# Four conditioned sequence layers on eight cores: one redesign of every stage, with the order of the work kept

## The chip, the cores and the metric

The kernel runs as one program on the 8 cores of one Trainium2 chip. The batch of 16 is divided, two sequences to a core, and the cores exchange nothing. The metric is the device time in microseconds of the slowest core; the time before is the median of three runs.

## The reference

x is [16, 256, 256] (batch, tokens, width D), cond is [16, 256], and an int32 mask is [16, 256, 256, 11]. Four layers follow one another, all in fp32:

```
L0: mod = cond @ Wm + bm -> shift_a, scale_a, gate_a, shift_ff, scale_ff, gate_ff
    y = y + gate_a * s5(ln(y) * (1 + scale_a) + shift_a)          # a scan over 64 complex states
    scale_c, shift_c = split(cond @ Wc + bc)
    y = y + gate_ff * (gelu_tanh(mod_ff(ln(y)) @ W1 + b1) @ W2 + b2)      # hidden 1024
L1: q = cond where the row of v is not all zero;  sf = [v, q] @ W_self.T + b_self
    out = sf + sum over 2 directions of (softmax over 20 keys, 16 heads, of masked scores with
          label bias) @ values @ Wout + bout;   v = v + relu(out)
L2: emb = silu(cond) @ ada_w + ada_b -> shift, scale, gate for two MLPs (hidden 256, exact gelu; 512, tanh gelu)
    x = x + gate_msa * mlp(mod(ln(x)));  x = x + gate_mlp * mlp(mod(ln(x)))
L3: film = cond @ film_w + b;  x = x + attention(film1(rms(x))) @ proj_w + proj_b    # one head of 256
    x = x + gelu(film2(rms(x)) @ mlp_w1 + mlp_b1) @ mlp_w2 + mlp_b2        # hidden 1024
```

The s5 layer is `xs[l] = Lam_bar * xs[l-1] + B_bar u[l]` and `2 Re(C xs) + D_diag * u`, with `Lam_bar = exp(Lam * exp(log_step))`.

## The kernel before

A core holds its two sequences (b = 0, 1) as X, four tiles of 128 tokens by 256. The stages run in the order s5, ff0, gat (the graph attention), ssm, ff2, att, ff3. Within a stage sequence 0 goes ahead of sequence 1, and the stages of the two interleave. The order of the work is written out by hand: each of the five engines has a list of calls at the end of its block, runs it in order, and waits on counting semaphores. SyncE's list is the order of the loads.

Large products are made of fp32r parts. An operand is split into hi (rounded) and lo (the rest); three products (hi hi, lo hi, hi lo) are summed in PSUM. Weights come in 15 pieces of up to [128, 1024] through the ring `w_ring` of 3: `piece_hi` (L617) rounds a piece on ScalarE, `piece_lo` (L453) takes the rest on GpSimd, and only that frees the place in the ring.

A normalized stage goes: `norm_stats` and `norm_rows` on VectorE with `inv_stds` (L460) on GpSimd between them, `transposes` (L830) into XT (PSUM banks 0 and 1), `input_hi` (into h_hi) and `input_full` (into hT) on ScalarE (L636), `input_lo` (L1538, hT minus h_hi) on VectorE. `up_hi` and `up_lo` (L948, L955) fill one of four hidden banks per pair of 128 hidden rows. `hidden` (L652) writes the GELU into gT; `hidden_hi` (L1544) casts it to g_hi on VectorE; `split_hidden` (L342) takes g_lo, on GpSimd for the most part. `down_hi` and `down_lo` (L967, L975) sum into the OUT banks, and `gated` (L1552) and `residual` (L1561) update X.

The conditioning vectors are made as columns: `mods` multiplies each [128, 128] block of a weight matrix with cond, two columns wide (L804). Gates are needed along the free axis, so `gate_rows` makes two rows of 512, which go to DRAM and come back spread over 128 partitions (`gates`). The biases behind the down products are multiplied with the gates and added to X on GpSimd (`gate_bias_product`, L485, and `add_bias`, L500) once xn has been read; `bout` is added on VectorE. The s5 stage makes its cosines on VectorE and its sines on GpSimd (L469, L471) from two tables of 16 angles, rotates the input products, scans (L1582), and multiplies back (zs on VectorE, zc on GpSimd, L475).

## Time and profile before

| what | value |
|---|---|
| median of 3 runs | 214.23 us (212.91 to 214.47) |
| span of the profiled execution, slowest core (core 3) | 210.2 us |
| spans of the 8 cores | 203.4 to 210.2 us |
| profiled execution outside the span, taken from the median | 4.0 us |
| busy in the span: TensorE, VectorE, GpSimd, ScalarE | 176.7, 156.9, 99.4, 85.4 us |
| chain that ended last: TensorE, VectorE, DMA, issue, ScalarE | 51, 31, 7, 4, 3 % |

The profiler takes one execution and gives its span, from the first to the last instruction; the device time of that very execution isn't in the profile, so the difference to the median stands for what lies around the span. The busy time of an engine over the whole span says little here, since the stages have different limits; the rows below are cut by stage.

### The profile page before, as it was taken

To read this page: it belongs to the slowest core of one execution; us is meant where nothing else is said; L and a number is where in the kernel's file an instruction comes from. 1 tells how busy PE (TensorE), PEld (TensorE's weight loads), DVE (VectorE), ACT (ScalarE), POOL (GpSimd) and SP (SyncE) were. 2 spreads that over 40 slices of the span, in tenths; PEclk is the share of its full clock that TensorE was granted. 3 is DMA by queue.
4 is the path that set the end of the run, shared out by engine and by line. 5 is a ranking of instruction groups with operands and counts; after the bars stand their busy time and mean duration, and the time that the engine had idled before them with its cause. 6 is when DMAs were issued, how large, how long until landed. Compare 5 with 4: busy or idle time off the path is not lost.

```text
span 210.2 us, 3181 instructions; the slowest of 8 cores (203.4 to 210.2 us)
## 1 busy us (share of the span) xinstructions
PE 176.7 (84%) x1140; PEld 162.7 (77%) x1140; DVE 156.9 (75%) x359; ACT 85.4 (41%) x167; POOL 99.4 (47%) x85
## 2 busy tenths in 40 slices
PE   0294999689998997987999998489779797999995
PEld 0252899369997996986998997378669796999994
DVE  2839899968999659599896668976778479596420
ACT  2424231054763422415143376277233944772400
POOL 5104929431996992324234354732352605175830
PEclk9998599969888886888888868867888888888888
DMA  5899969319703009531100000200000000000011
GB/s 121 237 301 335 326 180 340 119 18 214 270 2 100 3 0 300 202 103 51 49 0 3 0 0 2 98 5 0 0 0 3 2 0 0 3 0 0 3 50 50
DMA packets 6335, 18.34 MB, mean 87 GB/s; under 512 B 936, under 2 KB 1960, under 8 KB 5936
## 3 DMA queue, kind: packets, MB, share of 16 engines
q1 hardware_dynamic: 6320, 18.15, 28.5%
q8 instruction: 9, 0.15, 0.3%
q14 instruction: 6, 0.05, 0.1%
HBM read 17.61 MB, written 0.53 MB: 86 GB/s over the span
## 4 chain that ended last, share of the span: by engine, by line
PE 51%; DVE 31%; DMA 7%; issue 4%; ACT 3%; SPq 2%; DVEq 0%; ACTq 0%
PE bank L804 9%; PE bank L948 7%; PE bank L967 7%; DMA wmod_r<-in_wmod_r 7%; PE bank L817 6%; DVE g_hi L1544 5%; PE bank L975 4%; DVE X L1561 4%; PE bank L820 4%; DVE xn L1334 3%; PE bank L1090 3%; DVE xn L1333 3%; PE bank L955 3%; SPq L352 2%; ACT gT L652 2%
## 5 line engine op out<-in xcount | busy, mean ns | idle before, releaser
L460 POOL TENSOR_TENSOR rstd<-var_eps,half_neg 128x2 f32<-128x2 f32 x12 | 8.8, 731 | 57.6 <-DVE var_eps L1333 31.4
L453 POOL TENSOR_TENSOR w_lo_ff<-w_ring,w_hi_ff 128x1024 fp32r<-128x1024 f32 x10 | 24.5, 2461 | 9.8 <-ACT w_hi_ff L617 9.8
L342 POOL TENSOR_TENSOR g_lo<-gT,g_hi 128x512 fp32r<-128x512 f32 x18 | 24.6, 1383 | 9.1 <-DVE g_hi L1544 9.1
L652 ACT ACTIVATE gT<-bank,cols 128x256 f32<-128x256 f32 x44 | 18.0, 472 | 22.6 <-PE bank L955 22.5
L967 PE MATMUL bank<-w_hi_ff,g_hi 128*128 128x256 f32 x80 | 23.0, 317 | 1.1 <-DVE g_hi L1544 1.0
L948 PE MATMUL bank<-h_hi,w_hi_ff 128*128 128x256 f32 x80 | 22.6, 312 | 0.9 <-ACT h_hi L636 0.9
L948 PE MATMUL bank<-h_hi,w_lo_ff 128*128 128x256 f32 x80 | 22.4, 309 | 0.0
L967 PE MATMUL bank<-w_lo_ff,g_hi 128*128 128x256 f32 x80 | 22.0, 303 | 0.0
L1544 DVE CAST g_hi<-gT 128x512 fp32r<-128x512 f32 x22 | 15.0, 699 | 9.4 <-ACT gT L652 9.3
L967 PEld LDWEIGHTS bank<-w_hi_ff,g_hi 128*128 128x128 f32 x80 | 17.5, 219 | 1.7 <-DVE g_hi L1544 1.7
L948 PEld LDWEIGHTS bank<-h_hi,w_hi_ff 128*128 128x128 f32 x80 | 17.8, 222 | 1.1 <-issue 1.1
L636 ACT ACTIVATE h_hi<-bank,MH,MS 128x256 fp32r<-128x256 f32 x20 | 10.2, 562 | 19.0 <-PE bank L830 18.9
L948 PEld LDWEIGHTS bank<-h_hi,w_lo_ff 128*128 128x128 f32 x80 | 17.9, 223 | 0.0
L967 PEld LDWEIGHTS bank<-w_lo_ff,g_hi 128*128 128x128 f32 x80 | 17.6, 220 | 0.0
L830 PE MATMUL bank<-ident,xn 128*128 128x128 f32 x48 | 10.7, 340 | 7.5 <-DVE xn L1334 5.0
L830 PEld LDWEIGHTS bank<-ident,xn 128*128 128x128 f32 x48 | 6.8, 175 | 10.1 <-DVE xn L1334 6.7
L1507 DVE BATCH_NORM_STATS2 stats<-X 128x6 f32<-128x256 f32 x24 | 8.9, 414 | 7.1 <-DMA X<-in_x 7.1
L955 PE MATMUL bank<-h_lo,w_hi_ff 128*128 128x256 f32 x80 | 13.8, 313 | 0.0
L1538 DVE TENSOR_TENSOR h_lo<-hT,h_hi 128x256 fp32r<-128x256 f32 x20 | 12.2, 637 | 1.9 <-ACT hT L636 1.7
L617 ACT ACTIVATE w_hi_ff<-w_ring 128x1024 fp32r<-128x1024 f32 x10 | 10.6, 1060 | 7.1 <-DMA w_ring<-in_piece 7.1
L975 PE MATMUL bank<-w_hi_ff,g_lo 128*128 128x256 f32 x80 | 12.7, 304 | 0.6 <-DVE g_lo L342 0.6
L1561 DVE TENSOR_TENSOR X<-X,upd 128x256 f32<-128x256 f32 x16 | 12.5, 823 | 0.0
...
## 6 DMA issues: line engine op xcount, KB each, us to landing
...
wmod_r<-in_wmod_r SPq DMA_DIRECT2D x1, 1024.0 KB, 13.7
...
```

The costliest lines, as they stand in the source:

```text
L342: eng.tensor_tensor(g_lo[b][:, 2 * j:2 * j + 2, :], gT[:, u % HBANKS, :].rearrange("p (m n) -> p m n", m=2), g_hi[b][:, 2 * j:2 * j + 2, : ...
L453: pool.tensor_tensor(piece(w_lo, i), w_ring[:, i % RING, 0:PIECES[i][2]], piece(w_hi, i), ALU.subtract).then_inc(w_lo_ready, 1)
L652: act.activation(gT[:, u % HBANKS, i * NTOK:(i + 1) * NTOK], PS[2 + u % HBANKS][:, i * NTOK:(i + 1) * NTOK], MLPS[n][1], bias=col(f"{n}_b1 ...
L804: mm = pe.matmul(dst, l, r, start=(i == 0), stop=(i == len(pairs) - 1))
L817: pe.matmul(dst, l, r, start=(i == 0), stop=False)
L830: tr = pe.transpose(XT[b][:, k * NTOK + t * P:k * NTOK + (t + 1) * P], xn[:, i, k * P:(k + 1) * P], ident[:, :])
L948: pe.matmul(dst, w1(part_, n, k, m), h_hi[:, b, k, :], skip_group_check=True, stop=False, start=(m == 2 * j and k == 0 and part_ is w_hi))
L955: mm = pe.matmul(dst, w1(w_hi, n, k, m), h_lo[:, b, k, :], skip_group_check=True, start=False, stop=(k == K - 1))
L967: pe.matmul(out_of(n, T * b + t), g_hi[b][:, m, t * P:(t + 1) * P], w2(w, n, m), stop=False, start=(m == 0 and w is w_hi and (n in WIDE or ...
L975: mm = pe.matmul(out_of(n, T * b + t), g_lo[b][:, m, t * P:(t + 1) * P], w2(w_hi, n, m), start=False, stop=(m == M - 1), skip_group_check= ...
L1544: dve.tensor_copy(g_hi[b][:, 2 * j:2 * j + 2, :].rearrange("p m n -> p (m n)"), gT[:, u % HBANKS, :])\
L1561: dve.tensor_tensor(X[:, i, :], X[:, i, :], upd[:, i, :], ALU.add).then_inc(x_ready[n], 1)
```

## The change

It alters how each stage does its work, in all stages at once, and keeps the stages and the course of the two sequences through them.

- Conditioning: cond is loaded 16 times side by side ([128, 2, 32]) and is the stationary operand; the weights are the moving one. Four products at four column positions of the array (`tile_position`) each write 32 partitions of a bank. ScalarE copies the bank (`mod_rows`), `mod_columns` transposes it, and VectorE adds the bias. Gate vectors are made in the same groups; `gate_rows` transposes a gate column, broadcast over 128, into a PSUM bank, and ScalarE copies it into `gates`. The way over DRAM goes.
- Biases: seven bias rows lie in 32 partitions as hi and lo parts, and `bias_in` adds one to a PSUM bank by one product with a column of ones and zeros (`pick`) broadcast. The v bias of the attention is two rows, hi and lo, two products per tile. GpSimd's bias work and `bout_sum` go.
- s5: tables of all four sines and cosines in [128, 2, 256] operations on VectorE, one operation where there were two for rotate, states and update; s5_diag and s5_out on ScalarE.
- ScalarE writes twice: `hidden` writes g_hi from the bank, and then the GELU in fp32 back into the bank; `input_full` writes back into XT. VectorE takes both lo parts from PSUM (`hidden_lo`, `input_lo`), 512 elements each. The cast and GpSimd's g_lo go. A hidden bank is free again when g_lo is there.
- The ring has 4 places; the loads are in a new order; GpSimd's first w_lo pieces stand behind the statistics of ff0. ff0's first sequence runs all four banks' hi products ahead of their low ones. TensorE begins with 14 products of a zero tile and has 3 more later. The mod groups 2, 3 and q, which were in the s5 and gat stages, stand inside ff0's queues.

```diff
+QUAD = 32
+QUADS = P // QUAD
+MOD = ["shift_a", "scale_a",
+       "shift_ff", "scale_ff", "scale_c", "shift_c", "gate_a", "gate_ff",
+       "shift_msa", "scale_msa", "shift_mlp", "scale_mlp", "gate_msa", "gate_mlp",
        "film1_scale", "film1_shift", "film2_scale", "film2_shift"]
 MOD_AT = {name: K * n for n, name in enumerate(MOD)}
...
+MOD_GROUPS = [("a", 0, 1, QUADS), ("r", MOD_AT["shift_ff"], 3, QUADS), ("2", MOD_AT["shift_msa"], 3, QUADS),
+              ("3", MOD_AT["film1_scale"], 2, QUADS), ("q", NMOD, 1, K)]
+GROUP = {g[0]: i for i, g in enumerate(MOD_GROUPS)}
...
-RING = 3
+RING = 4
...
+            load(cols[:, :], A["cols"], L["small"])
             load(X[:, 0:T, :], xv[:, 0:T, :], L["x0"])
+            load(cond[:, :, :], A["cond"], L["cond"])
+            load(wmod_a[:, :, :], A["wmod_a"], L["wmod_a"])
+            load(X[:, T:NT, :], xv[:, T:NT, :], L["x1"])
+            load(s5_b[:, :, :, :], A["s5_b"], L["s5_b"])
+            load(s5_c[:, :, :], A["s5_c"], L["s5_c"])
+            load(wmod_r[:, :, :], A["wmod_r"], L["wmod_r"])
...
+            load_piece(0)
+            load_piece(1)
+            load(bias_raw[:, :, :], A["bias"], L["bias"])
+            load_piece(2)
+            load_piece(3)
+            load_adj(0)
+            load_adj(1)
+            load(wmod_2[:, :, :], A["wmod_2"], L["wmod_2"])
             load(w_qpart[:, :, :], A["w_qpart"], L["w_qpart"])
-            load(cols[:, :], A["cols"], L["small"])
...
             inv_stds("s5", 1)
-            s5_sines()
+            inv_stds("ff0", 0)
             piece_lo(0)
             piece_lo(1)
-            s5_zc(0)
+            inv_stds("ff0", 1)
             piece_lo(2)
             piece_lo(3)
-            inv_stds("ff0", 0)
-            s5_zc(1)
             piece_lo(4)
-            gate_bias_product("ff0", 0)
-            inv_stds("ff0", 1)
-            split_hidden(pool, "ff0", 0, 0)
...
+            def mod_rows(name):
+                i = GROUP[name]
+                _, _, wide, quads = MOD_GROUPS[i]
+                act.wait_ge(mod_row_psum, i + 1)
+                act.activation(mod_row[0:QUAD * quads, 0:wide * P], mod_bank(i)[0:QUAD * quads, 0:wide * P], ACT.Copy)\
+                   .then_inc(mod_row_ready, 1)
+
+            def gate_rows(i):
+                act.wait_ge(gate_row_psum, i + 1)
+                act.activation(gates[:, i, :, :].rearrange("p b d -> p (b d)"), gate_bank(i)[:, :], ACT.Copy)\
+                   .then_inc(gates_ready, 1)
...
+                bank = PS[2 + u % HBANKS]
                 for i in range(2):
-                    act.activation(gT[:, u % HBANKS, i * NTOK:(i + 1) * NTOK],
-                                   PS[2 + u % HBANKS][:, i * NTOK:(i + 1) * NTOK], MLPS[n][1],
+                    act.activation(g_hi[b][:, 2 * j + i, :], bank[:, i * NTOK:(i + 1) * NTOK], MLPS[n][1],
+                                   bias=col(f"{n}_b1", 2 * j + i)).then_inc(g_hi_ready, 1)
+                for i in range(2):
+                    act.activation(bank[:, i * NTOK:(i + 1) * NTOK], bank[:, i * NTOK:(i + 1) * NTOK], MLPS[n][1],
                                    bias=col(f"{n}_b1", 2 * j + i)).then_inc(g_ready, 1)
 
             def gat_rsum(b):
...
+            mod_rows("a")
+            s5_modulate(0)
+            s5_trig()
+            s5_outputs()
+            s5_modulate(1)
+            mod_rows("r")
             piece_hi(0)
-            s5_modulate(0)
+            gate_rows(0)
             piece_hi(1)
-            s5_trig()
+            bias_round()
+            gate_rows(1)
             piece_hi(2)
-            s5_modulate(1)
-            piece_hi(3)
-            piece_hi(4)
             input_hi("ff0", 0)
             input_full("ff0", 0)
+            piece_hi(3)
             hidden("ff0", 0, 0)
             hidden("ff0", 0, 1)
             hidden("ff0", 0, 2)
             hidden("ff0", 0, 3)
             input_hi("ff0", 1)
             input_full("ff0", 1)
+            mod_rows("2")
+            mod_rows("3")
+            hidden("ff0", 1, 0)
+            mod_rows("q")
+            gate_rows(2)
+            hidden("ff0", 1, 1)
+            gate_rows(3)
...
+            def mod_rows(name, w, c):
+
+                i = GROUP[name]
+                _, _, wide, quads = MOD_GROUPS[i]
+                if i:
+                    pe.wait_ge(mod_ready, i)
+                if i == GROUP["2"]:
+                    pe.wait_ge(h_lo_ready, K)
+                for k in range(K):
+                    for q in range(quads):
+                        mm = pe.matmul(mod_bank(i)[QUAD * q:QUAD * (q + 1), 0:wide * P], c[:, k, :],
+                                       w[:, k, q * wide * P:(q + 1) * wide * P], start=(k == 0), stop=(k == K - 1),
+                                       tile_position=(0, QUAD * q), skip_group_check=True)
+                mm.then_inc(mod_row_psum, 1)
...
+            def mod_columns(name):
+
+                i = GROUP[name]
+                _, _, wide, quads = MOD_GROUPS[i]
+                pe.wait_ge(mod_row_ready, i + 1)
+                if i == 0:
+                    pe.wait_ge(consts_done, 4)
+                n = QUAD * quads
+                for j in range(wide):
+                    tr = pe.transpose(mod_bank(i)[:, j * P:j * P + n], mod_row[0:n, j * P:(j + 1) * P], ident[0:n, 0:n])
+                tr.then_inc(mod_psum, 1)
+
+            def gate_rows(i):
+
+                pe.wait_ge(mod_ready, (GROUP["r"] if i < 2 else GROUP["q"]) + 1)
+                if i:
+                    pe.wait_ge(gates_ready, i)
+                for b in range(B):
+                    for k in range(K):
+                        tr = pe.transpose(gate_bank(i)[:, b * D + k * P:b * D + (k + 1) * P],
+                                          mod[:, MOD_AT[GATE_OF[GATES[i]]] + k, b:b + 1].broadcast_to([P, P]), ident[:, :])
+                tr.then_inc(gate_row_psum, 1)
...
+            def bias_in(n, dst, start):
+
+                i = PICK.index(n)
+                pe.matmul(dst, pick[:, i:i + 1].broadcast_to([QUAD, P]), bias_rows[:, :], start=start, stop=False,
+                          skip_group_check=True)
...
+            def down(n, b, t, parts, first=False, last=False):
+
+                if first:
+                    if n in WIDE and b:
+                        pe.wait_ge(upd_ready["ff0"] if n == "ff0" else x_ready["ff3"], t + 1)
+                    if n == "ff0" and b == 0:
+                        pe.wait_ge(bias_ready, 1)
+                        pe.wait_ge(x_ready["s5"], T * (t + 1))
+                    bias_in(n, out_of(n, T * b + t), n in WIDE or t == 0)
+                if n in WIDE and b == 0:
+                    pe.wait_ge(w_lo_ready, LAST_PIECE[n] + 1)
+                M = MLPS[n][0] // P
...
+            first_warm(14)
+            mod_rows_a()
             transposes("s5", 0)
             transposes("s5", 1)
+            mod_columns("a")
+            keep_warm(PS[2][:, :], 3)
+            s5_in_mm(0)
+            transposes("s5", 2)
+            transposes("s5", 3)
+            mod_rows_r()
+            s5_in_mm(1)
+            mod_columns("r")
             gate_rows(0)
-            mods_rest(0)
...
             transposes("ff0", 0)
             transposes("ff0", 1)
-            s5_out_mm(1)
-            up_hi("ff0", 0, 1)
-            up_hi("ff0", 0, 2)
-            up_hi("ff0", 0, 0)
-            up_lo("ff0", 0, 0)
-            up_lo("ff0", 0, 1)
-            up_lo("ff0", 0, 2)
-            up_hi("ff0", 0, 3)
-            up_lo("ff0", 0, 3)
+            up("ff0", 0, 0, ("hi",), first=True)
+            up("ff0", 0, 1, ("hi",), first=True)
+            up("ff0", 0, 2, ("hi",), first=True)
+            up("ff0", 0, 3, ("hi",), first=True)
+            up("ff0", 0, 0, ("h_lo", "w_lo"), last=True)
+            up("ff0", 0, 1, ("h_lo", "w_lo"), last=True)
+            up("ff0", 0, 2, ("h_lo", "w_lo"), last=True)
+            up("ff0", 0, 3, ("h_lo", "w_lo"), last=True)
             transposes("ff0", 2)
             transposes("ff0", 3)
+            mod_rows_2()
             down_hi("ff0", 0, 1)
+            mod_columns("2")
             up_hi("ff0", 1, 0)
+            mod_rows_3()
             down_hi("ff0", 0, 0)
+            mod_columns("3")
             up_hi("ff0", 1, 1)
+            mod_rows_q()
             up_lo("ff0", 1, 0)
+            mod_columns("q")
             down_lo("ff0", 0, 0)
+            gate_rows(2)
             up_lo("ff0", 1, 1)
+            gate_rows(3)
             down_lo("ff0", 0, 1)
             up_hi("ff0", 1, 2)
...
+                dve.wait_ge(h_hi_ready, K * (p + 1))
+                dve.wait_ge(hT_ready, K * (p + 1))
+                dve.tensor_tensor(h_lo[:, b, :, :].rearrange("p k n -> p (k n)"), XT[b][:, :],
+                                  h_hi[:, b, :, :].rearrange("p k n -> p (k n)"), ALU.subtract).then_inc(h_lo_ready, K)
+
+            def hidden_lo(n, b, j):
                 u = use(n, b, j)
+                dve.wait_ge(g_hi_ready, 2 * (u + 1))
                 dve.wait_ge(g_ready, 2 * (u + 1))
-                dve.tensor_copy(g_hi[b][:, 2 * j:2 * j + 2, :].rearrange("p m n -> p (m n)"), gT[:, u % HBANKS, :])\
-                   .then_inc(g_hi_ready, 1)
+                dve.tensor_tensor(g_lo[b][:, 2 * j:2 * j + 2, :].rearrange("p m n -> p (m n)"), PS[2 + u % HBANKS][:, :],
+                                  g_hi[b][:, 2 * j:2 * j + 2, :].rearrange("p m n -> p (m n)"), ALU.subtract)\
+                   .then_inc(g_lo_ready[u % HBANKS], 1)
 
             def gated(n, b):
...
+            s5_inverse()
             norm_stats("s5", 0)
-            s5_diagonal()
-            s5_scalars()
-            silu()
-            s5_weights()
+            s5_decay()
+            s5_angles()
             norm_rows("s5", 0)
             norm_stats("s5", 1)
             mods_a()
-            s5_angles()
+            s5_weights()
             norm_rows("s5", 1)
-            s5_cosines()
-            gate_pair(0)
-            s5_outputs()
-            s5_rotation()
+            s5_rot_tables()
             s5_rotate(0)
+            s5_scan(0)
+            s5_waves()
+            s5_states(0)
+            s5_rotate(1)
+            s5_scan(1)
+            mods_ff0()
+            s5_states(1)
+            s5_update(0)
+            norm_stats("ff0", 0)
+            silu()
+            norm_rows("ff0", 0)
+            s5_update(1)
+            norm_stats("ff0", 1)
+            bias_split()
+            input_lo("ff0", 0)
+            norm_rows("ff0", 1)
+            hidden_lo("ff0", 0, 0)
+            hidden_lo("ff0", 0, 1)
+            hidden_lo("ff0", 0, 2)
+            hidden_lo("ff0", 0, 3)
+            input_lo("ff0", 1)
+            mods_2()
             label_counts(0)
-            s5_scan(0)
-            s5_rotate(1)
-            gated("s5", 0)
-            residual("s5", 0)
-            s5_scan(1)
-            norm_stats("ff0", 0)
-            mods_ff0()
-            norm_rows("ff0", 0)
-            gate_pair(1)
-            mods_2()
             label_products(0)
-            gated("s5", 1)
-            residual("s5", 1)
-            input_lo("ff0", 0)
-            norm_stats("ff0", 1)
-            bout_sum()
-            norm_rows("ff0", 1)
-            hidden_hi("ff0", 0, 0)
-            hidden_hi("ff0", 0, 1)
-            hidden_hi("ff0", 0, 2)
-            hidden_hi("ff0", 0, 3)
+            mods_3()
             label_bias(0)
-            input_lo("ff0", 1)
+            mods_q()
+            hidden_lo("ff0", 1, 0)
+            gated("ff0", 0)
+            hidden_lo("ff0", 1, 1)
+            residual("ff0", 0)
             label_counts(1)
```

## Rows read from the trace of the kernel before

**Rows 1.** Spans and granted clock of all cores.

```profile
core 3: 210.2 us, clock 0.817
```

**Rows 2.** Busy time by stage; columns: us, then engines (instructions), clock, DMA.

```profile
0.00:46.70 46.70, 31.76 (x155) 25.36 (x156) 35.15 (x111) 13.15 (x23) 21.43 (x29) 0.89 0.74 222
46.70:80.50 33.80, 31.55 (x234) 30.58 (x233) 28.11 (x45) 15.41 (x34) 26.45 (x17) 0.83 0.37 103
80.50:119.00 38.50, 35.97 (x234) 33.95 (x235) 31.14 (x65) 13.06 (x23) 12.52 (x9) 0.78 0.26 87
119.00:137.90 18.90, 14.46 (x85) 12.90 (x83) 15.96 (x39) 11.20 (x20) 10.75 (x9) 0.76 0.08 28
137.90:157.90 20.00, 16.51 (x104) 15.31 (x105) 14.77 (x34) 10.21 (x20) 6.76 (x6) 0.76 0.00 1
157.90:180.20 22.30, 19.63 (x139) 18.34 (x138) 16.74 (x43) 12.64 (x29) 7.34 (x5) 0.81 0.00 1
180.20:210.20 30.00, 26.80 (x198) 26.27 (x196) 15.02 (x26) 9.71 (x21) 14.15 (x11) 0.81 0.06 19
```

**Rows 3.** Page, part 2: what the DMA engines moved, in 40 equal slices.

```profile
GB/s 121 237 301 335 326 180 340 119 18 214 270 2 100 3 0 300 202 103 51 49 0 3 0 0 2 98 5 0 0 0 3 2 0 0 3 0 0 3 50 50
```

**Rows 4.** Chain that ended last, in order of time: start, us, what.

```profile
5.85 13.69 DMA wmod_r<-in_wmod_r
...
106.80 3.06 PE bank L804 x20
...
119.03 0.53 PE bank L830 x4
119.56 2.01 PE bank L804 x16
...
196.94 2.13 PE bank L967 x16
```

**Rows 5.** Timeline of GpSimd and VectorE where they meet: start, us, engine.

```profile
22.36 5.29 POOL L453 TENSOR_TENSOR w_lo_ff<-w_ring,w_hi_ff 128x1024 fp32r<-128x1024 f32 x2
...
23.00 4.79 DVE L1333 TENSOR_SCALAR s_tmp<-s_sinT,sc 128x256 f32<-128x256 f32 x2
...
69.57 2.76 POOL L342 TENSOR_TENSOR g_lo<-gT,g_hi 128x512 fp32r<-128x512 f32 x2
...
69.88 0.68 DVE L1619 TENSOR_TENSOR h_lo<-bank,h_hi 128x512 fp32r<-128x512 f32 x1
...
128.75 2.28 DVE L1561 TENSOR_TENSOR X<-X,upd 128x256 f32<-128x256 f32 x2
```

**Rows 6.** Groups by line and shape, whole span, as in the page's part 5.

```profile
L342 POOL TENSOR_TENSOR g_lo<-gT,g_hi 128x512 fp32r<-128x512 f32 x18 | 24.6, 1383 | 9.1 <-DVE g_hi L1544 9.1
...
L652 ACT ACTIVATE gT<-bank,cols 128x256 f32<-128x256 f32 x44 | 18.0, 472 | 22.6 <-PE bank L955 22.5
...
L1544 DVE CAST g_hi<-gT 128x512 fp32r<-128x512 f32 x22 | 15.0, 699 | 9.4 <-ACT gT L652 9.3
...
L1561 DVE TENSOR_TENSOR X<-X,upd 128x256 f32<-128x256 f32 x16 | 12.5, 823 | 0.0
...
L636 ACT ACTIVATE hT<-bank,MH,MS 128x256 f32<-128x256 f32 x20 | 10.2, 570 | 0.0
...
L617 ACT ACTIVATE w_hi_ff<-w_ring 128x1024 fp32r<-128x1024 f32 x10 | 10.6, 1060 | 7.1 <-DMA w_ring<-in_piece 7.1
...
L1619 DVE TENSOR_TENSOR h_lo<-bank,h_hi 128x512 fp32r<-128x512 f32 x2 | 1.4, 678 | 0.0
...
L1337 DVE SCALAR_TENSOR_TENSOR sc<-sc 128x1 f32<-128x1 f32 x7 | 1.1, 158 | 0.2
```

**Rows 7.** Timeline of TensorE and ScalarE: start, us, engine.

```profile
34.77 3.63 PE L804 MATMUL bank<-cond_silu,wmod 128*128 128x2 f32 x32
...
38.33 1.88 PE L804 MATMUL bank<-s_wgate,cond_silu 128*2 128x512 f32 x4
...
183.04 1.57 ACT L652 ACTIVATE gT<-bank,cols 128x256 f32<-128x256 f32 x4 [1.55 <-PE bank L955]
```

856 lines of the change are left out of this document (375 added, 481 removed).

## The prediction

> **What bounds it now.** I read the spans first: core 3 is the slowest, 210.2 us at a granted clock of 0.817 [rows 1]. The median of three runs is 214.23, so 4.0 us lie outside the span, and I keep them. Then the windows cut at the stage borders [rows 2]. From 46.7 us on TensorE is busy for 31.55 of 33.8 us in ff0, 35.97 of 38.5 in the graph attention and 26.8 of 30 in ff3; ssm and ff2 have holes (14.46 of 18.9, 16.51 of 20), and before 46.7 it stands idle for a third. The chain in order of time says what fills that first stretch: wmod_r lands 13.7 us after its issue, at 19.5 [rows 4], behind 3.9 MB. Only then do the small conditioning products run. The other loss is VectorE against GpSimd. While GpSimd ran two w_lo pieces (5.29 us) two s_tmp operations took 4.79 us; an X update took 2.28 for two [rows 5]. Each VectorE operation that is a copy, a scalar operation from SBUF, or has two SBUF inputs ends with the GpSimd operation it meets. One that reads PSUM and one SBUF tile doesn't wait: 0.68 us at 69.88 beside two g_lo operations [rows 5]. So the mean cast takes 0.70 and the mean X update 0.82 [rows 6].
>
> **Prices.** A split product of 256 columns takes 0.133 us (16 in 2.13), a transpose 0.13 (4 in 0.53) [rows 4]. An fp32 product of 512 columns takes 0.94 (four records, two products, 1.88 us) [rows 7], so 0.47 for 256. ScalarE's activations of 256 follow one another at 0.40 (4 in 1.57) [rows 7], input ones at 0.5, a w_hi piece 1.06, a w_lo piece 2.4 (half of 5.29, less in the quiet) and a tiny VectorE operation 0.16, or 0.2 with its wait; 512 elements 0.68 [rows 5, 6].
>
> **New without a row: the strips.** Groups a, r, 2, 3 and q are 8, 8, 8, 8 and 4 fp32 products of 128, 384, 384, 256 and 128 columns: at 0.94 per 512 that is 1.9, 5.6, 5.6, 3.8 and 0.9, together 17.8 us one after the other. The upper bound is that sum, the lower a quarter of it, 4.5, as four strips of 32 columns lie side by side. The nearest rows, the 2-column products that they replace (3.63 us for 32 records) [rows 7], say nothing on overlap. I take the quarter, since each strip writes its own partitions and nothing orders them but the queue; the other end is a rival. The Trainium skill (TensorE: Matmul & The Clock Gate, Measured speedup vs the span model) gives 2.38 times for three column strips; by that the sum below would be 2 to 3 us more, an estimate from that page.
>
> **Start to ff0, 46.7 us now.** 0.74 MB less stands ahead of wmod_r (no w_qpart, pieces 0 and 1; 0.5 MB of gates in it): at 330 GB/s [rows 3] it lands at 17.3. x1 comes before the pieces, at 9.7. VectorE has its statistics at 11.0, MS at 11.4; ScalarE modulates to 12.5 and has the trig at 12.8. From there VectorE runs on, with GpSimd quiet: weights 1.5, rows 0.7, tables 1.9, rotate 1.1, scan 0.7, waves 1.9, states 0.7, rotate 1.1, scan 0.7: 23.1. (r: 17.3 to 18.7, the second input product by 20.7, so neither is late.) mods_ff0 1.0, gate transposes 0.5, s5 output products 4 x 0.47: 26.6. Update 1.35, statistics 1.25, rstd 0.75: 30.0. GpSimd then starts w_lo pieces 0 and 1 with no wait, ahead of VectorE's two xn operations, and each ends with one piece: 34.9. Transposes 0.3, h_hi 1.0 and the hops 0.3: the first ff0 product at 36.5. Gain 10.2.
>
> **ff0, 33.8 us now.** Splitting the first half into hi and low parts hides the wait for h_lo: hi to 38.6, low 39.0 to 43.3. Tile 1's xn meets pieces 2 and 3 and is there at 43.5. Then ScalarE is the queue: piece 3, table 1.3, four hidden banks at 1.6 (two were 0.8), 40.3 to 46.7; input hi and full 2.0, mod_rows 2 0.5: 49.2. TensorE, in order, has transposes, strips 2 (1.4) and down(0,1) done at 48.2 and waits 1.0 at mod_columns 2. Up(1,0), strips 3, down(0,0), up(1,1), strips q and up_lo(1,0) follow to 56.5. hidden(1,0) 1.6 and the copy for q: TensorE waits 1.9 more, to 58.4. Down_lo and gate transposes to 60.0; then ScalarE without a gap: gate copy, hidden(1,1), gate copy, pieces 4 and 5, hidden(1,2), pieces 6 and 7, row sums, hidden(1,3): 71.1. VectorE's residual(0) and label_products(1) meet pieces 4 to 7, so gat_input_lo ends at 74.4. Behind it TensorE still has gat_self 1.1, nz 0.2, down(1,1) with its bias 2.3 and the two low parts 2.1: 80.1. Gate and residual 1.2: X at 81.3. The stage is 44.8, a loss of 11.0. The early start is thus handed back.
>
> **Graph attention, 38.5 now.** mods_3 goes (2.1 of the 3.06 at 106.8) [rows 4], but gat_wT(0,1) then waits for ScalarE's copy: gain 1.0. Piece 9 is loaded early, its w_lo ends 1.3 sooner, and so does kv_hi. Four bias products cost 0.4 net. Gain 1.9. One operation less per tile in gat_residual is beside TensorE's chain.
>
> **ssm, ff2.** The rest of mods_3 (2.01 at 119.56) [rows 4] stands in front of the first up product, where h_hi is ready a microsecond earlier by the input price: gain 0.8. The g_hi cast is off the path, but down_lo waits for ScalarE's second pair (0.8) and VectorE's 0.7 instead of cast and subtraction: equal. The xn of ff2 still meets pieces 11 and 12. With 0.5 from earlier g_lo the ssm gains 1.3. In ff2 xn and casts no longer meet g_lo and bias operations, 1.2, less 0.2 for bias products: 1.0.
>
> **Attention, ff3.** Eight rows of the v bias are 1.06 us on TensorE's chain: loss 1.0. In ff3 TensorE is full; it waits some 0.6 less for g_hi, 0.5 goes to bias products, and input_hi(1) behind four doubled hidden banks comes late by 0.4: loss 0.3. The last store is as before.
>
> **Sum.** -10.2 + 11.0 - 1.9 - 1.3 - 1.0 + 1.0 + 0.3 = -2.1: a span of 208.1, so 212.1 us.
>
> Bounds of what has no row: a bias product (32 partitions) 0.07 to 0.13 each; ScalarE writing back to PSUM 0.35 to 0.57 per activation (the row of the input activations is the dear end [rows 6]); 17 warming products at the start beside the DMAs: 0, for they end before 8 us, when wmod_a lands; if not, 1. GpSimd loses 18 g_lo operations of 1.38 [rows 6] and the bias sums, which costs nothing.
>
> **Rivals.**
> *The ff0 waits close up* (0.25). TensorE was busy 31.55 of 33.8 there [rows 2]; with 3 of strips, 0.5 of bias and 2 of transposes its own work is 37. If ScalarE's and GpSimd's queues are hidden by it, the stage is 37, not 44.8: 204.3. For it: the chain names ScalarE nowhere in ff0 but once. Against it: the order puts each mod copy behind hidden banks.
> *Strips side by side only in part* (0.12), two to one: 8.9 instead of 4.5, of which 2.5 shows: 214.6. The page named above, with its 2.38 times for three strips, says about this.
> *Strips one after the other* (0.15). The side that ends slower. Price 13.3 us more: r +3.7 ahead of the second rotate (3.3 shows), 2 and 3 inside TensorE's ff0 queue (+6.5), q 0.7. 9 to 11 show: 217 to 223, say 221. It is slower than before once more than 2.1 shows, at a strip overlap below about 2.2.
> *ScalarE's doubled writes dear* (0.10): at 0.57 a bank takes 2.3, above TensorE's 1.6 per up bank; ff0 and ff3 lose 3 each: 218.
> The forecast has the rest, 0.38, with its own range 208.5 to 215.5. That the redesign does nothing is not a case apart: it lies within.
>
> **Chances and range.** About 1% is what a measurement can tell here; below 212.1 and above 216.4 decide. Half of the forecast and the first rival are faster: 0.45. The other half and the partial overlap (less a little) are the same: 0.27. Slower: 0.28. The range goes from just under the first rival, 203.5, into the serial strips, 220.
>
> **What will show it.** The first ff0 up product at 36 to 37 us; xn of ff0 tile 0 taking 4 to 5 us for two; the four strip products with starts far closer than 0.7 us; TensorE waits in ff0 at mod_columns and at g_hi of bank (1,3); VectorE's X update before the graph attention ending near 81; ff3 30 us long. I am wrong if wmod_r lands after 20, if strips follow one another, or if ff0 ends before 76.

## The result and the profile after

The changed kernel takes 217.86 us (median of 6 executions, 216.88 to 224.56), the kernel before 214.35 (6 executions, 212.91 to 214.75). The ratio is 1.0162, 95% interval 1.0092 to 1.0232: 1.6% slower, where I had forecast 1% faster. The time lies inside the range given, on the other side of no change. Executions in which the cores of one die ran longer at a lower granted clock are left out of all comparisons of times from here on, for every kernel alike; the profiled one of the changed kernel is of this kind, and its stages are read on core 3, of the other die. Run again beside the experiments it took 217.04 to 218.64, 1.025 of before (1.012 to 1.039).

First the spans. The upper fence is the kernel before, the lower one the changed kernel.

```profile
core 5: 203.4 us, clock 0.924
```

```profile
core 2: 210.0 us, clock 0.927
core 3: 210.8 us, clock 0.919
core 4: 215.8 us, clock 0.913
```

My reference was core 3 of before, at 0.817 [rows 1]. Core 5 of the same execution had 0.924 and was 6.8 us shorter. So the two kernels have to be compared at like clock: core 5 of before with core 2 of the changed one, 203.4 against 210.0. The redesign costs 6.6 us of span in this pair, more than the ratio shows. The experiments' calls bear this out: in four executions of the kernel before, on two other chips, every core had 0.89 or more, and they took 207.21 to 209.57 us. Against these the changed kernel, whose cores had 0.89 to 0.94 in its 216.9 to 218.6 us, is some 4% slower.

The stages of the changed kernel on core 3, in the columns of [rows 2], cut at the same events: first ff0 product, X update before the graph attention, end of gat_out, first ff2 product, first att product, first ff3 product.

```profile
0.00:37.84 37.84, 24.33 (x121) 15.20 (x122) 27.80 (x79) 13.28 (x28) 9.99 (x21) 0.85 0.80 251
37.84:86.50 48.66, 40.57 (x284) 36.07 (x285) 30.77 (x52) 25.47 (x57) 17.52 (x8) 0.83 0.33 108
86.50:120.40 33.90, 30.96 (x230) 27.36 (x230) 29.03 (x64) 13.23 (x26) 11.03 (x7) 1.00 0.10 32
120.40:138.80 18.40, 12.66 (x74) 9.82 (x72) 13.52 (x28) 12.69 (x24) 6.17 (x4) 0.93 0.00 1
138.80:158.70 19.90, 16.90 (x110) 15.21 (x111) 10.41 (x29) 12.91 (x28) 1.38 (x2) 0.90 0.01 1
158.70:181.90 23.20, 20.25 (x146) 17.64 (x146) 18.28 (x41) 12.80 (x30) 6.12 (x4) 1.00 0.00 1
181.90:210.80 28.90, 25.48 (x200) 23.93 (x199) 11.02 (x24) 14.90 (x37) 0.69 (x1) 1.00 0.06 19
```

GpSimd is down from 99.4 to 52.9 us and VectorE from 156.9 to 140.8; neither shows in the time. The start is 8.9 us shorter, ff0 14.9 longer (33.8 to 48.7), the graph attention 4.6 shorter. Of the 48.66 us of ff0 TensorE is busy 40.57, at a clock of 0.83, while it has 1.00 in the graph attention. The kernel before had 0.83 in ff0 too [rows 2], but by another course, as the windows below show.

**The start of ff0.** Timeline of core 3: start, us, engine, and in brackets the idle time before with what ended it.

```profile
30.91 4.82 POOL L454 TENSOR_TENSOR w_lo_ff<-w_ring,w_hi_ff 128x1024 fp32r<-128x1024 f32 x2
31.05 4.84 DVE L1359 TENSOR_SCALAR xn<-X,mv,rstd 128x256 f32<-128x256 f32 x2
...
37.84 3.75 PE L951 MATMUL bank<-h_hi,w_hi_ff 128*128 128x256 f32 x16 [1.21 <-ACT h_hi L589]
```

As forecast, GpSimd starts both w_lo pieces just ahead of the two xn operations, and these take 4.84 us. But the 16 hi products shown then take 3.75 us, 0.23 each, where I had put 0.133.

**The end of ff0**, same core: VectorE, then ScalarE, then TensorE.

```profile
69.95 1.32 DVE L1359 TENSOR_SCALAR pen<-cnt 128x80 f32<-128x80 f32 x1
71.20 3.29 DVE L1614 TENSOR_TENSOR adj_w<-adj,cols 128x880 f32<-128x880 int32 x1
74.41 0.68 DVE L1556 TENSOR_TENSOR g_lo<-bank,g_hi 128x512 fp32r<-128x512 f32 x1
76.83 0.68 DVE L1556 TENSOR_TENSOR g_lo<-bank,g_hi 128x512 fp32r<-128x512 f32 x1
...
63.78 0.60 ACT L559 ACTIVATE gates<-bank 128x512 f32<-128x512 f32 x1 [3.17 <-PE bank L865]
...
72.12 0.89 ACT L604 ACTIVATE g_hi<-bank,cols 128x256 fp32r<-128x256 f32 x2
...
72.83 0.88 ACT L607 ACTIVATE bank<-bank,cols 128x256 f32<-128x256 f32 x2
...
77.66 0.55 PE L784 MATMUL bank<-h_hi,w_lo_gat 128*128 128x256 f32 x1 [4.10 <-DVE g_lo L1556]
78.01 0.41 PE L784 MATMUL bank<-h_hi,w_hi_gat 128*128 128x256 f32 x1
...
78.22 0.41 PE L784 MATMUL bank<-h_hi,w_lo_gat 128*128 128x256 f32 x1
```

ScalarE is done with hidden(1,3) at 73.7 (72.83 and 0.88), 2.6 us after the 71.1 of the forecast; it got its first gate copy 3.8 us late, at 63.78 for 60.0, and made up 1.2. VectorE is later still: its label work for the second batch element meets GpSimd's w_lo pieces 4 to 6 (POOL L454, three in 6.30 us from 67.25), and the last two g_lo stand behind it. Since a hidden bank is free only when its g_lo is there, gat_self, which writes such a bank and waits for the g_lo of all four, can't start. TensorE waits 4.10 us. And behind the wait its products follow one another at 0.21 us (78.01, 78.22).

**The clock.** Windows of 3 us, core 3; the clock is the third number from the right.

```profile
33.00:36.00 3.00, 0.67 (x3) 0.28 (x3) 3.00 (x3) 0.00 (x0) 2.74 (x2) 0.61 0.38 93
36.00:39.00 3.00, 1.79 (x7) 1.42 (x8) 2.83 (x9) 2.33 (x5) 0.43 (x1) 0.50 0.39 86
39.00:42.00 3.00, 3.00 (x16) 3.00 (x15) 3.00 (x3) 1.84 (x2) 3.00 (x3) 0.50 0.71 264
...
60.00:63.00 3.00, 2.33 (x11) 2.27 (x12) 0.77 (x2) 0.62 (x3) 0.00 (x0) 0.66 0.00 0
...
75.00:78.00 3.00, 0.34 (x1) 0.37 (x2) 2.96 (x6) 1.06 (x1) 2.43 (x2) 0.50 0.00 0
78.00:81.00 3.00, 3.00 (x15) 2.71 (x14) 0.27 (x2) 0.00 (x0) 1.71 (x1) 0.50 0.64 217
```

At three places at and in ff0 TensorE waits (4.0 and 1.8 us for xn, 1.8 at mod_columns q, 4.1 for g_lo), and each time it comes back at 0.50, the level of 1.2 GHz, for some microseconds. A split product takes 0.21 there and 0.12 at 1.00. Between 39 and 42 the engine is busy all the time and gets 16 products done; a window full of split products at 1.00 holds 27 (run 4 below, 78 to 81).

The kernel before, core 3 and then core 5:

```profile
58.00:61.00 3.00, 3.00 (x25) 3.00 (x24) 2.96 (x4) 2.28 (x3) 3.00 (x3) 0.81 0.00 0
```

```profile
64.00:67.00 3.00, 0.90 (x7) 0.46 (x6) 3.00 (x7) 0.61 (x3) 1.38 (x1) 0.94 0.32 126
67.00:70.00 3.00, 3.00 (x15) 3.00 (x16) 2.63 (x5) 2.57 (x6) 2.72 (x2) 0.50 0.00 0
```

Core 3 had 0.81 almost all through ff0 and a product every 0.133 us, the price of the forecast. Core 5, at 1.00, had one half-clock stretch in ff0, also behind idle time. So such stretches are not new; the changed kernel has three where core 5 of before has one.

### The profile page after: what moved, and what is told of

Its sections match the earlier page's. It is cut to its first block, busy times and chain, and to the rows that moved or that the text cites. A ratio compares the mean times of both kernels' runs of the same rounds, so it can differ in the third digit from the quotient of the medians.

```text
span 215.8 us, 3164 instructions; the slowest of 8 cores (210.0 to 215.8 us)
## 1 busy us (share of the span) xinstructions
PE 172.6 (80%) x1156; PEld 146.6 (68%) x1156; DVE 142.6 (66%) x312; ACT 104.8 (49%) x226; POOL 52.2 (24%) x47
## 4 chain that ended last, share of the span: by engine, by line
PE 45%; DVE 32%; ACT 12%; issue 5%; DMA 3%; SPq 1%; POOL 0%; DVEq 0%; ACTq 0%
PE bank L985 14%; PE bank L951 10%; PE bank L784 4%; DVE xn L1359 4%; ACT bank L607 3%; DVE X L1572 3%; DMA wmod_a<-in_wmod_a 3%; ACT g_hi L604 3%; PE bank L805 3%; DVE xn L1358 3%; PE bank L787 2%; PE bank L886 2%; PE bank L1110 2%; ACT h_hi L589 2%; PE bank L909 2%
## 5 line engine op out<-in xcount | busy, mean ns | idle before, releaser
L454 POOL TENSOR_TENSOR w_lo_ff<-w_ring,w_hi_ff 128x1024 fp32r<-128x1024 f32 x10 | 24.1, 2424 | 21.1 <-ACT w_hi_ff L548 21.1
L604 ACT ACTIVATE g_hi<-bank,cols 128x256 fp32r<-128x256 f32 x44 | 19.0, 501 | 15.6 <-PE bank L951 15.6
L1556 DVE TENSOR_TENSOR g_lo<-bank,g_hi 128x512 fp32r<-128x512 f32 x22 | 15.2, 689 | 16.7 <-ACT bank L607 16.7
L607 ACT ACTIVATE bank<-bank,cols 128x256 f32<-128x256 f32 x44 | 18.7, 488 | 0.0
L985 PEld LDWEIGHTS bank<-w_hi_ff,g_hi 128*128 128x128 f32 x80 | 16.7, 209 | 1.8 <-issue 0.7
L589 ACT ACTIVATE h_hi<-bank,MH,MS 128x256 fp32r<-128x256 f32 x20 | 10.5, 591 | 15.1 <-PE bank L805 15.1
L1359 DVE TENSOR_SCALAR xn<-X,mv,rstd 128x256 f32<-128x256 f32 x16 | 16.3, 1059 | 1.0 <-POOL rstd L461 1.0
L951 PE MATMUL bank<-h_hi,w_hi_ff 128*128 128x256 f32 x80 | 15.0, 326 | 2.0 <-ACT h_hi L589 2.0
L951 PEld LDWEIGHTS bank<-h_hi,w_hi_ff 128*128 128x128 f32 x80 | 13.0, 230 | 2.6 <-issue 2.6
L951 PE MATMUL bank<-h_hi,w_lo_ff 128*128 128x256 f32 x80 | 13.5, 293 | 0.0
L1549 DVE TENSOR_TENSOR h_lo<-bank,h_hi 128x512 fp32r<-128x512 f32 x10 | 6.9, 690 | 8.7 <-ACT bank L589 8.6
L1565 DVE TENSOR_TENSOR upd<-bank,gates 128x256 f32<-128x256 f32 x12 | 4.7, 422 | 10.9 <-PE bank L985 10.8
L951 PEld LDWEIGHTS bank<-h_hi,w_lo_ff 128*128 128x128 f32 x80 | 11.7, 202 | 0.0
```

What stands on the lines that cost most here:

```text
L454: pool.tensor_tensor(piece(w_lo, i), w_ring[:, i % RING, 0:PIECES[i][2]], piece(w_hi, i), ALU.subtract).then_inc(w_lo_ready, 1)
L589: act.activation(to[k], XT[b][:, k * NTOK:(k + 1) * NTOK], ACT.Identity, bias=MH[:, j, k, b:b + 1], scale=MS[:, j, k, b:b + 1]).then_inc(r ...
L604: act.activation(g_hi[b][:, 2 * j + i, :], bank[:, i * NTOK:(i + 1) * NTOK], MLPS[n][1], bias=col(f"{n}_b1", 2 * j + i)).then_inc(g_hi_rea ...
L607: act.activation(bank[:, i * NTOK:(i + 1) * NTOK], bank[:, i * NTOK:(i + 1) * NTOK], MLPS[n][1], bias=col(f"{n}_b1", 2 * j + i)).then_inc( ...
L951: mm = pe.matmul(dst, w1(w, n, k, m), h[:, b, k, :], skip_group_check=True, start=fresh, stop=(last and i == len(parts) - 1 and k == K - 1))
L985: mm = pe.matmul(out_of(n, T * b + t), g[b][:, m, t * P:(t + 1) * P], w2(w, n, m), start=False, skip_group_check=True, stop=(last and i == ...
```

## The experiments

Each edit is made in the changed kernel, or where said in before; the diffs name the calls of one engine's order. The runs are compared with 216.9 to 218.6 us of the changed kernel, median 217.7. They come from five calls on five chips: runs 0, 1, 2 and 5; 3, 4, 6 and 7; 8 to 11; 12 to 14; and 15. The changed kernel itself was run again only in the first; the kernel before, run in all five, had medians of 213.6, 213.4, 213.4, 213.0 and 210.7, so a difference of a microsecond between calls says little. The borders of the stages are medians over the eight cores; they are read from each core's timeline.

**0. The changed kernel again.**

> The changed kernel as it is, as the base of the experiments on this chip. Both theories expect what was measured: 216 to 219 us, 1.01 to 1.02 of the kernel before, first ff0 product at 37 to 40 us, the X update before the graph attention ending at 86 to 88.

217.04 to 218.64 us. Borders, with those of before:

```
median of 8 cores, us    first ff0   X before gat   first ssm   first ff2   first ff3   end
before                   45.4        79.1           119.0       135.1       178.6       208.7
changed, run again       38.2        86.9           122.4       139.1       184.3       213.5
```

Stage by stage that is -7.2, +15.0, -4.4, +0.6, +1.7 and -0.9: +4.8.

**1. Label work early.**

> VectorE's label work of the second batch element (counts, products, bias) is put ahead of residual(ff0, 0), into VectorE's idle time at 58 to 66 us. Theory A (the end of ff0 is late because VectorE's label products, 3.3 us beside GpSimd's w_lo pieces 4 to 6 instead of 1.07, stand ahead of the last g_lo operations, so that TensorE waits 4.1 us for g_lo): adj_w takes 1.1, TensorE's wait of 4.1 shrinks to 1.5, the stage is 2.5 us shorter, 214.5 to 215.5 us. Theory B (ScalarE's queue with its doubled GELU writes and the pieces holds the end of ff0): the last hidden bank starts at 72 as before, at most 1 us is gained, 217. Theory C (TensorE's own added work fills the stage): nothing, 217.9.

```
-label_bias(0) mods_q() hidden_lo(ff0,1,0) gated(ff0,0) hidden_lo(1,1) residual(ff0,0) label_counts(1) label_products(1) hidden_lo(1,2) label_bias(1)
+label_bias(0) label_counts(1) mods_q() hidden_lo(ff0,1,0) label_products(1) gated(ff0,0) label_bias(1) hidden_lo(1,1) residual(ff0,0) hidden_lo(1,2)
```

214.62 and 216.10 us: 2 to 3 us gained; theory A had said 214.5 to 215.5. The border before the graph attention goes from 86.9 to 85.8 although ff0 started 0.7 later. For A, but not far from B's "at most 1".

**2. Pieces 4 to 6 early.**

> ScalarE rounds the weight pieces 4 to 6 right behind mod_rows 3, in its idle time at 54.5 to 58.9 us, so that GpSimd's w_lo pieces 4 to 6 run at 56 to 62 and no longer beside VectorE's residual and label work. Theory A (VectorE's label work meets these pieces): X update 0.75 instead of 1.87 to 3.96, adj_w 1.07 instead of 3.3, TensorE's wait of 4.1 us for g_lo below 1, the stage 4 us shorter, 213.5 to 214.5 us. Theory B (ScalarE's doubled writes are the queue): only the 3.7 us of pieces ahead of the last hidden bank go, and 2.5 to 3 come out, 215. Theory C (TensorE's own work): nothing, 217.9.

```
 mod_rows("3")
+piece_hi(4) piece_hi(5) piece_hi(6)
 hidden("ff0", 1, 0)
...
-piece_hi(4) piece_hi(5)     # stood behind gate_rows(3)
-piece_hi(6)                 # stood behind hidden("ff0", 1, 2)
```

215.83 us, a single execution: 0.8 above theory B's 215 and further from the other two. The wait for g_lo is down to 1.3 us, but a new one has come. Two of TensorE's waits, core 3 (us in total, times, longest):

```profile
PE bank L819 <- DVE MH L1490: 3.8, 1, 3.8
...
PE bank L784 <- DVE g_lo L1556: 1.3, 1, 1.3
```

And the timeline of GpSimd and VectorE there:

```profile
53.66 5.99 POOL L454 TENSOR_TENSOR w_lo_gat<-w_ring,w_hi_gat 128x512 fp32r<-128x512 f32 x3 [9.76 <-ACT w_hi_gat L548]
55.49 1.88 DVE L1362 SCALAR_TENSOR_TENSOR MS<-mod,cols 128x4 f32<-128x4 f32 x1
57.30 2.38 DVE L1490 COPY MH<-mod 128x4 f32<-128x4 f32 x1
```

A copy of four columns, 0.16 us elsewhere, takes 2.38: it waits for a whole piece. The collision had only been moved to mods_3, ahead of TensorE's mod_rows q.

**3. The same, pieces behind mods_3.**

> As the run with the pieces 4 to 6 rounded early, but GpSimd waits with their w_lo until VectorE has done mods_3, whose small SBUF operations met them there and took TensorE's 4.1 us of waiting for g_lo over as 3.8 us of waiting for mods_3. Theory A (VectorE meeting GpSimd, wherever): neither wait is left, the X update before the graph attention ends 4 us earlier than in the changed kernel, at 83, and 214 us. Theory B (ScalarE's queue of doubled writes holds the stage): about 1.5 us, 216.

```
+piece_lo(4, (mod_ready, GROUP["3"] + 1))     # GpSimd waits for mods_3
```

210.33 to 212.55 us, a gain of 6.7: more than theory A's 4. The wait for mods_3 is gone, that for g_lo 1.3:

```profile
PE bank L784 <- DVE g_lo L1556: 1.3, 1, 1.3
```

Removing a wait of 4.1 us (2.8 of it) shortened ff0 from 48.7 to 42.4, by 6.3. What is above 2.8 can have come from the collisions of residual and from the clock, which run 4 shows to count; this run doesn't divide it.

**4. The waits kept, but filled.**

> The changed kernel with all its waits, but TensorE's idle times at 30 to 37 us, at 58 to 60 and at 73.5 to 77 are filled with products that write nothing that is read (14, 8, 4, 8 and 18 of 512 columns in bf16). Theory D (what ff0 loses beyond its waits is the clock: behind each of these three idle times the granted clock is 0.50 and a split product takes 0.21 instead of 0.12 us): the clock stays at 1.0 there, the first 24 up products take 2.9 instead of 5.5 us, the stretches behind the two other waits 1.2 and 1.8 less, and 4 to 5 us come out, 213.5. Against it (only the waits themselves count): no gain, or up to 1.5 us slower where the added products outlast a wait, 218 to 219.5.

```
 s5_out_mm(1)
+keep_warm(14)   transposes(ff0,0)   +keep_warm(8)   transposes(ff0,1)   +keep_warm(4)
 up_lo("ff0", 1, 0)
+wait_g_lo(pe, 2)   keep_warm(8)    mod_columns("q")
 down_hi("ff0", 1, 0)
+wait_g_lo(pe, 4)   keep_warm(18)   gat_self(0)
```

212.08 to 212.58 us, 5.4 below the changed kernel, with 52 products added that nothing reads and no wait removed. Core 3, three of the windows shown above, and between them a new one:

```profile
36.00:39.00 3.00, 2.66 (x19) 1.95 (x18) 2.83 (x9) 2.77 (x5) 0.62 (x1) 1.00 0.77 254
...
60.00:63.00 3.00, 2.69 (x24) 2.52 (x23) 0.82 (x2) 3.00 (x8) 0.03 (x1) 1.00 0.03 5
...
69.00:72.00 3.00, 3.00 (x17) 2.60 (x17) 3.00 (x2) 0.93 (x3) 2.72 (x2) 0.66 0.31 126
...
78.00:81.00 3.00, 3.00 (x27) 3.00 (x27) 1.25 (x3) 0.63 (x1) 0.00 (x0) 1.00 0.55 175
```

By stage, us from the first ff0 product to the X update before the graph attention, and from the first ff2 product to the first ff3 product, cores 0 to 7:

```
ff0, run 0             49.8  49.2  48.7  48.7  48.8  49.5  48.9  48.7
ff0, run 4             45.2  45.3  45.3  45.3  45.3  45.2  45.3  45.3
ff2 and att, run 0     44.4  45.7  42.9  42.9  45.7  45.8  45.7  42.9
ff2 and att, run 4     44.3  45.7  42.9  42.9  42.9  42.9  42.9  42.9
```

In ff0, where the products were added, 3.4 us or more came out on every core. One stretch at half clock is left on core 3, behind a wait of 2.0 us for X that ends at 67. The rest of the 5.4 lies mostly in ff2 and the attention, where nothing was filled: there a core takes 42.9 or 45.7 us, and fewer cores took the long course in this run.

The forecast's pricing of a wait at its own length is refuted by the 3.4 us of ff0. The Trainium skill (TensorE: Matmul & The Clock Gate, HAM oscillation — how this bites in real kernels) says that a kernel which lets the engine idle again and again starts each following stretch at half clock; the trace agrees for the three stretches at 0.50 above, which are gone once their waits are filled.

The two courses in the late stages: cores 1 and 2 of run 0, the window that holds the transposes of att and the products behind them.

```profile
154.00:157.00 3.00, 3.00 (x12) 2.44 (x13) 0.89 (x2) 2.20 (x5) 0.00 (x0) 0.50 0.00 0
```

```profile
154.00:157.00 3.00, 3.00 (x21) 2.61 (x21) 1.16 (x2) 1.90 (x4) 0.00 (x0) 1.00 0.00 0
```

Both had waited 2.2 us for xn. Core 1 fell to 0.50, core 2 not; from X update to X update core 1 took 12.5 us and core 2 9.6. That is the 2.8 us between 45.7 and 42.9 in the table: a wait of 2.2 us costs the clock on one core and not on another, and this makes much of the spread of the spans.

**5. xn of ff0 clear of GpSimd.**

> GpSimd's w_lo pieces 0 and 1 wait for xn of ff0's first batch element, pieces 2 and 3 for that of the second, so that xn takes 0.75 instead of 4.85 us and the first ff0 product starts at 33.5 to 34 instead of 37.8. If the stages are one chain, the 4 us come out whole: 213.5 to 214.5. If ff0 gives an early start back, as the forecast had it (ScalarE's queue and the landing of the conditioning weights set its end), less than 1 comes out: 217.

```
-piece_lo(0)                         +piece_lo(0, (xn_ready, nth("ff0", T - 1) + 1))
-piece_lo(2)                         +piece_lo(2, (xn_ready, nth("ff0", NT - 1) + 1))
```

214.63 to 215.53 us, 1.011 of before (0.999 to 1.024): 3 us gained. The first ff0 product starts 4.5 us earlier (33.7), the graph attention 2.8 earlier (84.1). So an early start is handed back in part, not whole. This is neither the "comes out whole" nor the "less than 1" of the expectation.

**6. ScalarE writes once.**

> ScalarE writes each hidden bank once (the GELU in place, two operations of 0.4 us instead of four), and VectorE casts g_hi from the bank ahead of its subtraction, 22 casts of 0.69 us. Theory B (ScalarE's doubled writes are the queue of ff0 and ff3): 18 us of ScalarE's work go, the hidden banks follow at 0.8, and 2 to 3 us come out, 215. Theory A (VectorE is the late one): VectorE's 15 us more stand ahead of the same g_lo operations, 2 to 4 us slower, 220 to 222.

```
-activation(g_hi<-bank) x2;  activation(bank<-bank) x2     +activation(bank<-bank) x2
+dve.tensor_copy(g_hi <- bank) ahead of the subtraction in hidden_lo
```

214.68 to 216.51 us: 2 us faster. Theory B is partly right: ScalarE's queue costs something in ff0 (48.7 to 47.1). Theory A had expected 220 to 222 and is wrong in this, though VectorE's share rises: TensorE now waits for its casts (core 2, the whole span).

```profile
PE bank L982 <- DVE g_hi L1552: 5.0, 3, 1.8
```

**7. Combined.**

> Together: w_lo pieces 0 to 3 behind the xn operations of ff0, pieces 4 to 6 rounded early and split behind mods_3, the label work of the second batch element spread over VectorE's idle times at 63 to 67 us, and pieces 11 to 13 behind the X update and xn that they met in ssm, ff2 and att. Theory A: 4 us at the start, 4 at the end of ff0, 2 each in ssm with ff2 and in att, of which half may be given back: 207 to 211 us, faster than both kernels. Theory B: ScalarE's queue eats the first two, 213 to 214.

```
 runs 3 and 5, and
+gated(ff0,0) label_counts(1) label_products(1) hidden_lo(1,1) residual(0) label_bias(1) hidden_lo(1,2)
+piece_lo(11) behind X of ssm; piece_lo(12) behind xn of ff2; piece_lo(13) behind xn of att
```

205.44 to 206.97 us, median 206.1, 11.6 below the changed kernel and under the range of the expectation (207 to 211). First ff0 product 33.5, X before gat 78.0, ff2 129.2. Nothing of the redesign was taken back for this; only GpSimd's and ScalarE's pieces and VectorE's labels stand elsewhere.

**8. Combined, one write.**

> The combined kernel with one ScalarE write per hidden bank and the cast by VectorE, which in the changed kernel alone gave 2 us (215.9). Where ScalarE's queue is what is left (theory B), it gives 1 to 2 again: 204.5 to 205.5. Where VectorE's queue now counts more, 207 to 208.

207.34 to 210.10 us, median 208.6, 0.978 of before (0.971 to 0.985): 2.5 us slower than run 7, more than the expectation had even where VectorE's queue counts. So the doubled write costs 2 us in the changed kernel and is worth 2.5 in the combined one: the same edit with two signs. That VectorE, no longer blocked, decides between them is argued and was not tried apart.

**9. Combined, ScalarE's mod copies earlier.**

> The combined kernel with ScalarE's copy of mod_rows 2 ahead of input_full(ff0, 1) and that of mod_rows q ahead of hidden(ff0, 1, 0), so that TensorE's waits at mod_columns 2 (0.85 to 1.1 us) and q (1.8) go. They were terms of the forecast (1.0 and 1.9 us). If they are worth their length: 2 us, 204.4. If also their clock: 3 us, 203.4. If ScalarE, who has as much to do as before, gives the time back: 206.

```
-input_hi(ff0,1) input_full(ff0,1) mod_rows("2")        +input_hi(ff0,1) mod_rows("2") input_full(ff0,1)
-hidden(ff0,1,0) mod_rows("q")                          +mod_rows("q") hidden(ff0,1,0)
```

202.87 to 204.78 us, median 204.5, 0.955 (0.949 to 0.961): 1.6 gained by the medians, as the first case had it (204.4), and less than the 2.7 us of the two waits together (0.85 and 1.8).

**10. Combined, remaining waits filled.**

> The combined kernel (206.4 us) with TensorE's remaining idle times ahead of gate_rows 0, ahead of and behind the transposes of ff0, ahead of mod_columns q, and ahead of the transposes of ff2 and att filled with products that nothing reads. The half clock still stands for 3 to 9 us in each core behind such waits. Theory D (a wait of TensorE of 1.8 us or more is followed by some microseconds at half the clock): the stretches at 0.50 go and 2 to 3 us come out, 203.5 to 204.5. If the clock doesn't follow from the waits: 206 to 208.

202.66 to 204.31 us, 0.951 (0.946 to 0.957): 3 us gained, as theory D had it, at clocks of 0.96 to 1.00.

**11. No warming products.**

> The changed kernel without its 17 warming products (14 at the start, 3 ahead of the s5 products). The forecast priced them at nothing: 217.9 us. If they carry the clock over the start: the s5 products run at half clock and the first ff0 product comes 0.5 to 1.5 us later, 218.5 to 219.

Six executions, 224.1 to 224.9 us, above both cases. In five of them six or all eight cores had a clock below 0.89, most of them 0.81, and in the sixth two, so none gives a time to set beside 217.7. Two cores of the profiled execution kept 0.93 and took 209.3 and 213.4 us, like the changed kernel's; those at 0.81 took 220.2 to 222.3. The first ff0 product came at 37.5 (38.2 with them), so the start loses nothing. What the products do to the clock is another matter: in the same call, on the same chip, no core had less than 0.89 in the 13 executions of runs 8 to 10, which have them. These differ from this kernel in more than the products, so it stays open whether the missing products brought the 0.81.

**12. The kernel before, with the 17 warming products.**

> The kernel before with only the 17 warming products of the changed one (14 at the start, 3 ahead of the first s5 products). Theory E (these products, priced at nothing in the forecast, decide whether a core is granted 1.00 or 0.81 for the rest of the run): most cores show 0.9 instead of 0.80, and 213.4 us become what single cores of it took at 0.92, 203.4 us of span for the fastest, so 206 to 209 us. Then the redesign alone costs 8 us or more. Against it: the clock stays at 0.80 and the time at 213 to 214.

208.94 to 211.83 us in three executions, 0.992 of before (0.984 to 1.001). Theory E holds for the clock in part and falls for the time: in these three the cores had 0.86 to 0.92, and over all executions of the call 13 of 80 cores were below 0.86 where in the kernel before 46 of 104 were, but at most 1.6% of time comes with it.

**13 and 14. Everything, and the same from a cold start.**

> The combined kernel with both later gains: ScalarE's copies of mod_rows 2 and q brought forward, and TensorE's remaining waits filled (without the fill ahead of mod_columns q, where no wait is left). The two gave 3.3 and 2.2 us; the wait at mod_columns q is in both. If the rest adds: 201 to 202 us. If they overlap: 203.

> The same without the 17 warming products at the start, the filled waits kept. Theory E (the products at the start carry it): most cores fall to 0.81, 210 to 213 us. If a TensorE without idle stretches later is enough, the clock stays at 0.96 and above and the time within 1 us of the run with them.

201.15 and 202.13 us with the 17 products, 201.54 to 202.46 without, at clocks of 0.95 to 0.99 in both: the first case of run 13, and the second of run 14. Where the later waits are filled, the products at the start are worth nothing that can be measured; here the clock stays up without them.

**15. Everything, without the five products ahead of ff2.**

> As the run with everything together (201.2 and 202.1 us), without the 5 filling products ahead of the transposes of ff2: the borders of that run show ssm 1.8 us longer (16.5 for 14.7) than without fills, and what follows to ff3 2.9 us shorter (41.5 for 44.4). If the clock behind is held by the other fills: the 1.8 come out, 199.5 to 200.5. If these 5 products hold it: ff2 falls to half clock and the time is 202 to 203.

199.20 to 202.08 us, median 201.0, 0.963 of before (0.942 to 0.984; before took 207.2 to 209.6 in this call). ssm is 14.9 us again for 16.5, and ff2 to ff3 42.5 for 41.5: the five cost 1.6 and gave 1.0 back. The 0.6 us between are less than these executions differ, so this run has the lowest median, some 17 us below the changed kernel, and isn't told apart from run 13 by its time.

## Why the prediction was wrong

The sum was -2.1. Over the medians of run 0 it is +4.8, and at like clock (core 5 of before, core 2 of the changed kernel) +6.6.

- **Outside the span:** I kept 4.0 us, the difference of a median and one span. Each execution's own time is 1.7 to 2.1 us above its slowest core. That term was wrong by some 2 us in the time, but it stands on both sides and doesn't bear on the change.
- **Start to ff0 (-10.2):** on core 3 its steps came about a microsecond late each (xn at 31.05 for 30.0, done at 35.9 for 34.9, first product at 37.8 for 36.5), with the collision as forecast. The gain was 7.2 over eight cores, since core 3 had the latest start of all in before (46.76, the median is 45.4).
- **The strips:** right. Group r, 16 records, takes 1.50 us where 8 fp32 products of 384 columns one by one are 5.6, an overlap of 3.8; group 3 takes 1.07 for 3.8, an overlap of 3.5. The rivals with strips in part or in series are out. The Trainium skill (TensorE: Matmul & The Clock Gate, Measured speedup vs the span model) gives 2.38 times for three column strips; for four, the trace has 3.8 and 3.5.

```profile
18.03 1.50 PE L819 MATMUL bank<-wmod_r,cond 128*32 128x384 f32 x16
...
52.99 1.07 PE L819 MATMUL bank<-wmod,cond 128*32 128x256 f32 x16
```

- **ff0 (+11.0): the step that failed.** Measured +15.0. What failed is the price of a product, 0.133 throughout ff0 and a wait worth its length, read from a core that kept 0.81 there and never waited long [rows 2, 4]. In the changed kernel three stretches run at 0.21. On core 3 the first one makes the first GELU start at 43.34 where I had 40.3, of which 1.3 is the late start. The second, behind mod_columns q, brings the delay to 3.8 us (gate copy at 63.78 for 60.0), while the two waits themselves (0.85 and 1.81 for 1.0 and 1.9) came as forecast. The third stands behind gat_input_lo: from there to X it took 8.4 us for 6.9. Run 4 fills the waits and has ff0 at 45.3 us, where I had 44.8. The second miss is VectorE's queue: "gat_input_lo ends at 74.4" was 78.1. Of the 3.7 us, 2.6 were there already when ScalarE was done with hidden(1,3). The other 1.1 lie in VectorE's queue: I had let residual(0) and label_products(1) meet the pieces, but not pen, and had not put the two last g_lo behind them, on which gat_self waits.
- **The rival "ff0 waits close up" (0.25)** is out: TensorE was busy 40.6 of 48.7 and waited. "Doubled writes dear" (0.10) is out by its price (the first GELUs of the four first hidden banks start at 43.34, 44.78, 46.22 and 47.65, 1.44 us a bank and 0.36 an activation), though the queue costs 2 us (run 6).
- **Graph attention (-1.9):** -4.6 on core 3, most of it clock: TensorE's busy time there is 30.96 for 35.97, at 1.00 for 0.78. Between core 5 of before and core 2 it is 36.4 against 34.1, -2.3, near the forecast; part of that is clock too, for core 5 had 0.91 there.
- **ssm and ff2 (-2.3), attention (+1.0), ff3 (+0.3):** -0.5 and -0.1 for ssm and ff2 on core 3, where the clock helped; over the medians of run 0 the ssm lost 0.6, and why is open. The attention lost 0.9 on core 3, but at 1.00 for 0.81, and so by luck as forecast. The pieces were to meet the X update of ssm and xn of ff2 again; run 7 shows what they cost (ssm 15.1 for 16.7). In the attention I missed that the ring of 4 brings piece 13 ahead of xn:

```profile
162.21 2.42 POOL L454 TENSOR_TENSOR w_lo_ff<-w_ring,w_hi_ff 128x1024 fp32r<-128x1024 f32 x1
162.28 2.76 DVE L1358 TENSOR_SCALAR xn<-X,rstd 128x256 f32<-128x256 f32 x2
```

  In before these two xn took 0.61 us at 161.71, and the piece followed. TensorE waited 0.68 us for them in the changed kernel. ff3 was 28.9 us for 30.0 at a higher clock, 29.1 against 28.1 at like clock.

The signs that I had named for being wrong (wmod_r after 20 us, strips one after another, ff0 ending before 76) didn't come; of the signs for being right, X near 81 failed, at 86.5. So the mechanism of the loss, an early start handed back in ff0, was foreseen in kind; its size was not, and with it the direction. What stays open: why in before most cores are held at 0.81 and in the changed kernel few, whether the 17 products at the start bear on that (runs 11 and 12), and how the 6.7 us of run 3 divide between the removed wait, the freed residual and the clock. No part of the redesign was taken out of the changed kernel alone except the doubled write; ring, bias products and s5 operations are judged by the trace only.
